# Six fc1 tiles of the MLP's first batch computed earlier, and two tiles of the next batch moved ahead of fc2, in a two-layer transformer kernel

### What does this kernel compute?

```python
x = x + attn_L0(ln(x) * (1 + scale) + shift)             # masked, rope
x = x + attn(_ln(x) * (scale1 + 1.0) + shift1) * gamma1  # L1, unmasked
h = _gelu_tanh((_ln(x) * (scale2 + 1.0) + shift2) @ Wfc1.T + bfc1)   # fc1: 256 -> 1024
x = x + (h @ Wfc2.T + bfc2) * gamma2                                 # fc2: 1024 -> 256
```

### What was edited?

TensorE's order around the end of the last unit, before and after (f counts the fc1 tiles; the number before it is the batch):

| before | after |
|---|---|
| shifted queries of group 3 | shifted queries of group 3 |
| | fc1 0: f 0, 1 (both in bank `XB`) |
| outputs of group 2, transposed scores of group 3, transposed outputs of group 2 | the same |
| fc1 0: f 0, 1 | fc1 0: f 2, 3 (both in the first bank of a new pair use) |
| outputs of group 3 | outputs of group 3 |
| fc1 0: f 2, 3 | fc1 0: f 4, 5 (both in its second bank) |
| transposed outputs of group 3 | transposed outputs of group 3 |
| fc1 0: f 4, 5 | fc1 0: f 6, 7 |
| gathered outputs | gathered outputs |
| fc1 0: f 6 | fc1 1: f 0 |
| projection | projection |
| fc1 0: f 7 | fc1 1: f 1 |
| transposed norm, fc2 0, fc1 1: f 0 to 7 | transposed norm, fc2 0, fc1 1: f 2 to 7 |

A new use of a pair of banks, `("fc1",)`, stands ahead of the last transposed scores in the rotation; the projection of the last unit takes that pair next and waits for six gelus. ScalarE reads a bank that holds two tiles only when both are done. Its first two gelus of batch 1 come ahead of a norm, and each gelu of a later batch waits for the split of the tile it overwrites.

```diff
@@ pair_order
             if u < UNITS:
                 order += [("s", u, (g + 2) % NG, a) for a in range(2)]
+            if (k, g) == (UNITS - 1, 2):
+                order.append(("fc1",))
     return order + [("projected", UNITS - 1)]
...
-DI = {use: n for n, use in enumerate(use for use in PAIR_USES if use[0] != "st")}
+DI = {use: n for n, use in enumerate(use for use in PAIR_USES if use[0] not in ("st", "fc1"))}
...
-def fc1_bank(f):
-    return bank_of("st", UNITS - 1, NG - 1, f % FC1_BANKS // 2) + f % 2
+EARLY = 6
+
+
+def fc1_at(i, f):
+
+    if i == 0 and f < EARLY:
+        return (XB if f < 2 else bank_of("fc1") + f // 4), f % 2 * T
+    return bank_of("st", UNITS - 1, NG - 1, f % FC1_BANKS // 2) + f % 2, 0
...
@@ scalar
             def gelus(i, hidden):
                 for f in hidden:
-                    act.wait_ge(fc1_done, i * NF + f + 1)
-                    nc.scalar.activation(gT[:, f, :], ps[:, fc1_bank(f), 0:T], ACT.Gelu_apprx_tanh,
+                    act.wait_ge(fc1_done, i * NF + (f | 1 if i == 0 and f < EARLY else f) + 1)
+                    if i > 0:
+                        act.wait_ge(g_parts, (i - 1) * NF + f + 1)
+                    bank, col = fc1_at(i, f)
+                    nc.scalar.activation(gT[:, f, :], ps[:, bank, col:col + T], ACT.Gelu_apprx_tanh,
                                          bias=bfc1_sb[:, f:f + 1]).then_inc(gelu_done, 1)
...
             gelus(0, range(5, NF))
+            gelus(1, range(0, 2))
             take_norm(NORMS - 2)
-            gelus(1, range(NF))
+            gelus(1, range(2, NF))
@@ tensor
             def pair_consumed(use):
-                if use[0] == "st":
+                if use[0] == "fc1":
+                    pe.wait_ge(gelu_done, EARLY)
+                elif use[0] == "st":
...
             def gathered_outputs(p):
                 pe.wait_ge(o_ready, NG * (p + 1))
                 take_xb("gathered", p)
+                if p == UNITS - 1:
+                    pe.wait_ge(gelu_done, 2)
...
@@ unit
                 if n < UNITS:
                     scores(n, 0, masked)
                     fill(n, 1)
+                else:
+                    fc1(0, range(0, 2))
                 outputs(k, 2)
...
                     outputs(k, 3)
+                else:
+                    fc1(0, range(2, 4))
@@ fc1
-                    if i == 0 and f < FC1_BANKS:
-                        pair_consumed(("st", UNITS - 1, NG - 1, f // 2))
-                    else:
+                    if i == 0 and f == 0:
+                        pe.wait_ge(w_lo_ready, PARTS)
+                        pe.wait_ge(xb_taken, XI["norm", UNITS + 1] + 1)
+                    elif i == 0 and f == 2:
+                        take_pair("fc1")
+                    elif i == 0 and f >= EARLY:
+                        pair_consumed(("st", UNITS - 1, NG - 1, f % FC1_BANKS // 2))
+                    elif i > 0:
                         pe.wait_ge(gelu_done, i * NF + f - FC1_BANKS + 1)
+                    bank, col = fc1_at(i, f)
...
-                            last = mm(ps[:, fc1_bank(f), 0:T], w[:, c, f * P:(f + 1) * P], h[:, i % 2, c, :],
+                            last = mm(ps[:, bank, col:col + T], w[:, c, f * P:(f + 1) * P], h[:, i % 2, c, :],
...
@@ rest
                     unit(k, masked)
+                outputs(UNITS - 1, 3)
+                fc1(0, range(4, 6))
+                transposed_outputs(UNITS - 1, 3)
+                fc1(0, range(6, NF))
+                gathered_outputs(UNITS - 1)
+                fc1(1, range(0, 1))
+                project_outputs(UNITS - 1)
+                fc1(1, range(1, 2))
+                transposed_norm(NORMS - 2)
                 pe.wait_ge(w_lo_ready, 2 * PARTS)
-                fc1(0, range(0, 2))
-                outputs(UNITS - 1, 3)
-                fc1(0, range(2, 4))
-                transposed_outputs(UNITS - 1, 3)
-                fc1(0, range(4, 6))
-                gathered_outputs(UNITS - 1)
-                fc1(0, range(6, 7))
-                project_outputs(UNITS - 1)
-                fc1(0, range(7, NF))
-                transposed_norm(NORMS - 2)
                 fc2(0)
-                fc1(1, range(NF))
+                fc1(1, range(2, NF))
                 transposed_norm(NORMS - 1)
```

### What did one profiled run look like?

How to read it: one execution, slowest core, us unless ns; L and a number is a source line. 1 busy time by engine, 2 the same in 40 slices (tenths; PEclk the granted TensorE clock), 3 DMA queues, 4 the chain that set the end, 5 groups by cost and what they waited for, 6 DMA issues and landing times.

```text
span 277.9 us, 6181 instructions
## 1 busy us (share of the span) xinstructions
PE 258.5 (93%) x2472; PEld 179.1 (64%) x2472; DVE 185.8 (67%) x511; ACT 143.2 (52%) x260; POOL 79.5 (29%) x130
## 2 busy tenths in 40 slices
PE   8998799999979999999999999998886999999991
PEld 3654466576647656755665665665463689999991
DVE  2347654866793446658986897899758168958561
ACT  2233355545535544556777777777685552425230
POOL 3311931391978232223304424230200203000000
PEclk9999999999999999999999999999999599999997
DMA  7992034004000000000000000000000000101101
GB/s 191 367 330 58 0 110 198 1 2 151 4 0 4 2 0 2 2 0 2 0 2 0 4 0 4 2 0 0 2 2 1 2 0 2 38 0 40 38 2 42
DMA packets 8189, 11.16 MB, mean 40 GB/s; under 512 B 1496, under 2 KB 7008, under 8 KB 8032
## 3 DMA queue, kind: packets, MB, share of 16 engines
q1 hardware_dynamic: 7456, 10.67, 11.8%
q10 hardware_dynamic: 704, 0.08, 0.2%
HBM read 9.69 MB, written 1.06 MB: 39 GB/s over the span
## 4 chain that ended last, share of the span: by engine, by line
PE 86%; DVE 7%; ACT 3%; issue 2%; DVEq 0%; ACTq 0%
PE ps L955 12%; PE ps L1030 10%; PE ps L1048 9%; PE ps L1142 9%; PE ps L1156 8%; PE ps L998 6%; PE ps L961 5%; PE ps L1076 4%; PE ps L1020 4%; PE ps L1055 4%; PE ps L904 3%; PE ps L987 3%; PE ps L1009 3%; DVE stack L695 3%; PE ps L937 2%
## 5 line engine op out<-in xcount | busy, mean ns | idle before, releaser
L695 DVE TENSOR_REDUCE stack<-ps 128x2 f32<-128x324 f32 (+1 forms) x128 | 67.5, 586 | 32.9 <-PE ps L998 32.7
L483 ACT ACTIVATE prob<-ps 128x768 f32<-128x768 f32 (+1 forms) x64 | 55.2, 915 | 30.0 <-PE ps L1030 30.0
L1030 PE MATMUL ps<-q,qk 32*128 32x256 f32 (+1 forms) x512 | 34.0, 380 | 0.1
L1048 PE MATMUL ps<-prob,vaug 128*32 128x256 f32 (+1 forms) x512 | 31.4, 363 | 2.6 <-ACT q L477 1.6
L1030 PEld LDWEIGHTS ps<-q,qk 32*128 32x128 f32 x512 | 23.6, 186 | 10.4 <-issue 9.5
L322 POOL TENSOR_SCALAR var_eps<-mv 128x2 f32<-128x2 f32 x12 | 2.6, 221 | 92.5 <-DVE mv L631 92.5
L536 ACT ACTIVATE prob<-ps,bfc_sb 128x256 f32<-128x256 f32 x32 | 15.0, 474 | 25.9 <-PE ps L1142 25.9
L955 PE MATMUL ps<-wqkv_sb,hT 128*128 128x512 f32 (+1 forms) x64 | 23.0, 492 | 0.0
L1048 PEld LDWEIGHTS ps<-prob,vaug 128*32 128x32 f32 x512 | 13.9, 110 | 14.1 <-issue 5.6
L477 ACT ACTIVATE q<-ps 128x256 f32<-128x256 f32 x32 | 12.2, 382 | 15.1 <-PE ps L1009 14.9
L1142 PE MATMUL ps<-h_hi,w_lo 128*128 128x256 f32 x64 | 19.2, 300 | 0.6 <-ACT prob L483 0.6
(11 more groups left out here) (123 smaller groups left out, 517.0 us busy)
## 6 DMA issues: line engine op xcount, KB each, us to landing
w_ada_sb<-in_w_ada1T SPq DMA_DIRECT2D x1, 1536.0 KB, 8.6
w_ada_sb<-in_wfc1T SPq DMA_DIRECT2D x1, 1024.0 KB, 5.0
gamma<-gamma_dram SPq DMA_DIRECT2D x1, 1024.0 KB, 6.6
w_ada_sb<-in_wfc2T SPq DMA_DIRECT2D x1, 1024.0 KB, 5.7
out<-xs SPq DMA_DIRECT2D x4, 256.0 KB, 2.6
wqkv_sb<-in_wqkvT SPq DMA_DIRECT2D x2, 384.0 KB, 8.9
xs<-in_x SPq DMA_DIRECT2D x2, 256.0 KB, 4.1
w_ada_sb<-in_w_adaT SPq DMA_DIRECT2D x1, 512.0 KB, 4.2
```

The costliest lines, as they stand in the source:

```text
L483: nc.scalar.activation(prob[:, g % 2, 2 * a:2 * a + 2, 0:cols], ps[:, bank:bank + 2, 0:cols], ACT.Exp, scale=scale).then_inc(exp_done, 1)
L695: nc.vector.tensor_reduce(stack[:, k % 2, :, GROUP * g + 2 * a + j, D], ps[:, bank_of(*use) + j, 0:cols].rearrange("p (t k) -> p t k", t=N ...
L1030: last = mm(ps[:, bank, col:col + T - q0], qk[slot(j), key_at(k, g), kt * P:(kt + 1) * P], q2[slot(j), g % 2, q0:T], start=not opened, sto ...
L1048: last = mm(ps[slot(j), OB, q0:T], vaug[L][:, k % 2, kt, j if L == 0 else GROUP * g + j, :], prob[:, g % 2, j, kt * T:kt * T + T - q0], st ...
```

### How fast was the old version?

| | |
|---|---|
| median of three runs | 278.54 us |
| the profiled execution's own time | 280.14 us |
| its span in the trace | 277.9 us |
| TensorE matmul, busy | 258.5 us (93%) |
| VectorE, busy | 185.8 us (67%) |
| ScalarE, busy | 143.2 us (52%) |
| TensorE's share of the chain that ended last | 86% |
| mean granted TensorE clock | 0.981 |

### Faster or slower?

The kernel needs nearly the same time, 0.49% less.

The changed kernel took 276.92 us (median of 20 runs, 275.0 to 278.46); the kernel before, run beside it, 278.34 us (median of 20). The ratio is 0.9951, with a 95% interval of 0.9929 to 0.9973: 1.4 us faster (0.8 to 2.0), where 4.1 us were forecast. That is 0.49%; the forecast gave a chance of 0.91 to a gain of over 0.5%.

A forecast was written before the change was run, and what follows sets the result against it. The prediction took TensorE to bound the kernel from the first fc1 tile to the last fc2. Filled gaps 2.16 plus clock 2.60 less a new wait 0.6, about 4.1 us, gave 274.4 us, range 273.5 to 276.5.

The forecast's parts named there:

- The waits to be filled, less a new one: TensorE before fc2 of batch 0: gaps of 1.60 and 0.56 us fill (2.16), less 0.6 us for the projection awaiting the sixth gelu.
- The clock: Last unit's scores, outputs and two fc1 tiles: TensorE kept busy holds its clock, giving back 0.71 + 0.59 + 1.30 = 2.60 us.
- the sum: End of the kernel: 2.16 us of gaps plus 2.60 of clock less 0.6 of new wait, about 4.1 us gained.
- The slack on VectorE: Later splits on VectorE were to keep about a microsecond of slack.
- The way to a slower end: Clock falls anyway, and new short waits bring a second fall into dense fc1 and fc2, some 3.3 us: 280.3 us.
- the case in which the clock falls once in the changed kernel as it did before: TensorE's clock merely falls once as before, without a second fall in fc1 and fc2: 277.0 us is left.

### Why the predicted gain was too high

The measured gain, 1.4 us of 278.3, comes from TensorE's idle time between the last attention unit and fc2. Traces are compared here from a fixed point, the start of the last unit's transposed scores of group 1. In two executions that both run this stretch at full clock, the last matmul comes 64.31 us after it in the kernel before and 62.66 in the changed one, 1.65 us earlier. Of that, 0.23 us is an earlier start of fc2 (22.84 us instead of 23.07), and the other 1.42 us are two fc1 tiles of batch 1 that are now done before fc2. The idle waits agree: TensorE stood still for 1.60 us behind the last shifted queries and 0.83 us for the first exponential of group 3, together 2.43; in the changed kernel three waits of 0.17, 0.32 and 0.43 us are left, 0.92. The difference is 1.51 us. The medians agree as well, if only executions with a mean clock of 0.989 or more are taken: 278.0 us before (32 executions) and 276.7 after (17 of 20), though not measured side by side.

Point by point:

- **The waits to be filled, less a new one: right in the net.** The forecast took 2.16 us of idle time and allowed 0.6 us for a new wait of the projection for the sixth gelu and for the short waits that stay, 1.56 us net. The traces show 1.51 us of waits and 1.65 us in all. Each of the two terms was some 0.3 us too small (2.43 and 0.92 were measured), and that these errors cancel is luck.
- **The clock: the step that failed.** The forecast added 2.60 us because in the one profile of before the TensorE clock is at half speed, 1.2 instead of 2.4 GHz, from about 216 to 223 us, and the matmuls there take that much longer than the same matmuls elsewhere. The loss is real there: that execution's last matmul comes 2.53 us later than in another execution of the same kernel whose clock never falls in this stretch, behind the same 1.60 us gap. But the execution was not the typical one. It took 280.14 us, 1.6 us more than the median of 278.54 from which the 2.60 us were taken. In 32 of 47 executions of the kernel before, the mean clock was 0.989 or more, which leaves no room for a fall of that size (it takes 0.012 off the mean by itself), and the median time 278.0 us; in 15 it was lower, and the median 280.0 us. The median of all 47 is 278.5 us, so it holds some 0.5 us of the loss and not 2.60.
- **For the execution that was profiled, the sum was right.** There fc2 was to start near 228.1 us, 22.9 us after the fixed point, and it starts 22.84 us after it in the changed kernel; the last matmul moved from 66.84 to 62.66 us, 4.18 us, where the sum was 4.16. Taken from that execution's own time, the sum gives 280.14 - 4.16 = 276.0 us, near the changed kernel's 276.6 us in its profiled execution.
- **Filling the gap alone gains nothing that the median shows.** With two fc1 tiles computed in the gap and thrown away, and nothing else changed, the kernel took 278.2 us (ratio 0.9994, 0.9966 to 1.0022). If the fallen clock were in every execution this would have been about 275.7.
- **The two parts gain only together.** The forecast did not say so. With the six tiles of batch 0 early but the batch 1 tiles left behind fc2, the kernel took 278.24 us (ratio 0.9980, 0.9947 to 1.0013, too wide to decide), and its last matmul came 64.08 us after the fixed point: fc2 starts no earlier without those tiles, because the projection waits for a gelu and fc2 for VectorE to read the projection. TensorE then stands still there, 1.14 and 0.46 us, instead of in the old gap. With the first two tiles behind the gap again instead of in it, everything later moves back by 1.60 us, and it took 278.69 us (1.0007, 0.9974 to 1.0040). The early tiles free the waits behind them, and the batch 1 tiles are the work that fills these. The batch 1 tiles moved in the old order, with no tile early, were not run.
- **The slack on VectorE: right.** The forecast expected the later splits of the gelus on VectorE to hold nothing up. From 230 to 264 us TensorE is busy for 33.96 of 34 us in the changed kernel.
- **The way to a slower end: not seen.** The forecast gave 277.0 us for the case in which the clock falls once in the changed kernel as it did before. 276.92 was measured, but that the numbers meet is luck: in the changed kernel's trace the clock does not fall there. 277.0 is 278.54 less the idle time alone, which fits because the typical execution had no fall to lose.

That executions of one program differ so is also what the Trainium skill states: "TensorE: Matmul & The Clock Gate", section "What's actually happening", says that the gate's timing is not tied to the start of the kernel, and that the same kernel therefore shows different numbers of matmuls at the low clock, counted at a kernel's start. The two traces of before show such a difference in the middle of one: 1.86 and 1.15 us for the same transposed scores behind the same gap. What the timing hangs on here, no run shows.

What stays open: whether a filled gap also makes falls of the clock rarer. A mean clock of 0.988 or less was seen in 19 of 59 executions of the kernels with the gap open and in 3 of 44 with it filled, which points that way, but the limit was chosen after the runs were seen. The means of 20 executions each, which would hold rarer falls, are 278.4 us before and 276.9 after, 1.5 us apart and hardly more than the medians. Where the clock fell in those three (all at 0.984, all of the changed kernel, 278.0 to 278.5 us long) no trace shows.

### What carries over to other kernels?

Before a loss in a profile is taken off the median, compare the profiled execution's own time with the median: a loss that is in the one and not in the other can't be won from the other. A mean clock alone does not tell where it fell; at the end of the kernel, where no matmul is left, a fall takes no time from TensorE. Filling an idle gap paid here only because later waits were filled with real work in turn; move work forward in a chain, up to the point where the next product can be done early, and look at what the later waits wait for. Executions of one kernel spread over 3 to 5 us here, but two traces of the same stretch at the same clock, counted from a common event, agreed to 0.04 us (23.07 and 23.08, 64.31 and 64.35), so they can show 0.2 us where medians can't.

### What was not expected of the hardware?

TensorE's clock fell to half in one execution and not in another of the same program behind the same 1.60 us of idle time (granted clock 0.57 and 0.50 against 1.00 in the same stretches, 216 to 222 us). Nor did it fall behind the same gap in the one profile of the changed kernel with the gap open (1.00 from 213 to 224 us). One such fall cost 2.53 us. In the execution with the fall no idle time of TensorE in the 6 us ahead of it was longer than 1.60 us (the others were 0.51 and 0.29 us).

The switch of ScalarE from exponentials to gelus takes 1.28 us of table load, and the first gelu starts 0.02 us after it in the changed kernel:

```profile
217.88 1.94 ACT L490 ACTIVATE prob<-ps 128x1024 f32<-128x1024 f32 x2 [0.66 <-PE ps L1044]
219.84 1.28 ACT L547 ACT_TABLE_LOAD   x1
221.14 0.84 ACT L547 ACTIVATE prob<-ps,bfc_sb 128x256 f32<-128x256 f32 x2
```

The Trainium skill, "ScalarE: Activation LUTs", section "What ACT_TABLE_LOAD costs", gives about 1283 ns for the load, as measured here, and a further 1380 ns of drain for each switch, of which this trace shows nothing: the load starts 0.02 us behind the last exponential, and the gelu 0.02 us behind the load.
